# Turned one-hots kept in DRAM, and the right operand of the scores spread by TensorE

**Profile.** One profiled execution on the slowest core, in us unless ns is written; L12 is line 12 of the kernel. 1 busy time (PEld: TensorE's weight loads), 2 busy tenths in 40 slices (PEclk: granted clock), 3 DMA queues, 4 the chain that ended last, 5 costly groups with the idle time before them and its releaser, 6 DMA issues. The chain is left out here.

```text
span 3571.3 us, 122686 instructions
## 1 busy us (share of the span) xinstructions
PE 2845.4 (80%) x44164; PEld 2032.0 (57%) x44164; DVE 2064.7 (58%) x10857; ACT 1154.8 (32%) x5313; POOL 999.1 (28%) x1406
## 2 busy tenths in 40 slices
PE   8798677777777777777576697469997978997985
PEld 6555577777777777777433333245554644554653
DVE  4476666666666666666554544225654554654562
ACT  0133344444444444444222233101114631112651
POOL 0265000000000000000073000017863527882530
PEclk9899555555555555555598655786777986876997
DMA  0233000000000000000052000003321223331210
GB/s 11 85 103 91 1 0 0 0 0 0 0 0 0 0 0 0 0 0 0 18 161 80 18 0 12 23 28 88 91 77 37 61 62 90 92 91 29 60 42 8
DMA packets 121110, 130.09 MB, mean 36 GB/s; under 512 B 74403, under 2 KB 93015, under 8 KB 120551
## 3 DMA queue, kind: packets, MB, share of 16 engines
q0 software_dynamic: 87040, 87.83, 9.2%
q1 hardware_dynamic: 31714, 37.24, 3.5%
q10 hardware_dynamic: 2306, 4.41, 0.3%
HBM read 124.83 MB, written 3.84 MB: 36 GB/s over the span
## 5 line engine op out<-in xcount | busy, mean ns | idle before, releaser
L673 PE MATMUL lstm_ps_b<-lstm_h_hi,lstm_w_rec 128*128 128x1 f16 x7584 | 390.5, 167 | 285.8 <-DVE lstm_h_hi L774 285.8
L673 PEld LDWEIGHTS lstm_ps_b<-lstm_h_hi,lstm_w_rec 128*128 128x128 f16 x7584 | 300.2, 105 | 337.7 <-DVE lstm_h_hi L774 337.7
L819 POOL TENSOR_TENSOR l_h_all<-lstm_o_scaled,lstm_tanh_c 128x2 f32 x632 | 124.5, 197 | 1276.7 <-DVE lstm_h_hi L774 1276.7
L763 DVE SCALAR_TENSOR_TENSOR lstm_terms_a<-lstm_acted_a 128x4 f32<-128x4 f32 x632 | 103.3, 164 | 403.4 <-ACT lstm_acted_a L725 403.4
L673 PE MATMUL lstm_ps_a<-lstm_h_hi,lstm_w_rec 128*128 128x1 f16 x7584 | 334.4, 167 | 0.0
L725 ACT ACTIVATE lstm_acted_a<-lstm_ps_a 128x6 f32<-128x6 f32 x632 | 111.2, 176 | 653.6 <-PE lstm_ps_a L681 653.6
L673 PEld LDWEIGHTS lstm_ps_a<-lstm_h_hi,lstm_w_rec 128*128 128x128 f16 x7584 | 295.9, 105 | 0.0
L1698 POOL DMA_INDIRECT mess_rows<-table,mess_index x170 | 215.6, 1268 | 249.2 <-DVE mess_index L1786 233.8
L778 DVE SCALAR_TENSOR_TENSOR lstm_h_lo<-lstm_tanh_c,lstm_o_scaled,lstm_h_hi 128x1 f16<-128x1 f32 x1264 | 274.5, 217 | 0.0
L1409 POOL DMA_INDIRECT scores_left<-table,scores_index x170 | 210.8, 1240 | 190.6 <-DVE scores_index L1497 151.0
L1411 POOL DMA_INDIRECT scores_right<-table_r,scores_index x170 | 209.7, 1234 | 51.8 <-issue 37.8
(11 more groups left out here) (375 smaller groups left out, 8151.8 us busy)
## 6 DMA issues: line engine op xcount, KB each, us to landing
gin_attr<-edge_attr SPq DMA_DIRECT2D x85, 125.0 KB
sums_dst_row<-dst_row SPq DMA_DIRECT2D x17, 312.5 KB, 3.5
sums_prev_row<-prev_row SPq DMA_DIRECT2D x17, 312.5 KB, 4.4
scores_attr<-small_attr_t SPq DMA_DIRECT2D x170, 15.6 KB, 2.6
scores_left<-table,scores_index POOLq DMA_INDIRECT x170, 4.2
scores_right<-table_r,scores_index POOLq DMA_INDIRECT x170, 3.9
mess_rows<-table,mess_index POOLq DMA_INDIRECT x170, 4.1
sums_rows<-x_table,sums_index POOLq DMA_INDIRECT x85
```

The costliest lines, as they stand in the source:

```text
L673: ins = pe.matmul(out[:, at:at + 1], w_rec[:, k, part, m:m + P], h_hi[:, before, k:k + 1], start=False, stop=False, skip_group_check=True)
L763: return dve.scalar_tensor_tensor(out=terms[:], in0=acted[:, 0:2, :], scalar=1.0, in1=acted[:, 2:4, :], op0=ALU.add, op1=ALU.mult)
L819: pool.tensor_tensor(mem.h_all[:, :, bass.ds(t + u, 1)].rearrange("p k one -> p (k one)"), o_scaled[:, u, 0:3:2], tanh_c[:, u, 0:3:2], ALU ...
```

**Timings so far.**

| | before |
|---|---|
| time, median of 3 runs | 3561.0 us (3556.3 to 3564.91) |
| profiled execution, its own time | 3573.11 us |
| its span | 3571.3 us |
| TensorE busy | 2845.4 us (80%) |
| VectorE busy | 2064.7 us (58%) |
| ScalarE busy | 1154.8 us (32%) |
| GpSimd busy | 999.1 us (28%) |
| mean granted TensorE clock | 0.68 |

**Task.**

```python
# isomorphism layer: what is summed over the edges of each node
msg = jax.nn.relu(x[src] + edge_attr)
agg = jax.ops.segment_sum(msg, dst, num_segments=n)

# GATv2, computed twice in the fourth layer
xl = (x @ Wl).reshape(n, h, c)
xr = (x @ Wr).reshape(n, h, c)
ee = (ea_all @ We).reshape(-1, h, c)
z = jax.nn.leaky_relu(xl[s] + xr[d] + ee, 0.2)
score = jnp.einsum('ehc,hc->eh', z, att)
m = jax.ops.segment_max(score, d, num_segments=n)
ex = jnp.exp(score - m[d])
den = jax.ops.segment_sum(ex, d, num_segments=n)
alpha = ex / den[d]
out = jax.ops.segment_sum(alpha[:, :, None] * xl[s], d, num_segments=n)
```

**Change tried.** The isomorphism layer also turns each tile's one-hot on TensorE, copies it out with ScalarE and writes it to DRAM (125 x 625 float16 a tile). The score stage reads it back and forms the right operand on TensorE from a table of high and low float16 parts in SBUF; it gathers only the left rows, as two float16 parts of the same total size. The edge term becomes one float16 matmul on stacked parts. The message stage reads the turned one-hots in place of turning them.

```diff
 def gin_messages
         def _(sp):
+            def write(i, u):
+                sp.wait_ge(hot_out, i * (2 * U) + (2 * u + 4))
+                sp.dma_start(mem.node_hots[:, bass.ds((i * U + u) * N, N)], node_hot[:, u, :]).then_inc(written[u], 16)
...
         def _(act):
                     act.wait_ge(message_ready, t + u + (U + 1))
                     act.activation(parts[:, u, 0, :], message[:, u, :], ACT.Relu).then_inc(hi_ready, 1)
+                    act.wait_ge(hot_ready, 2 * t + (2 * u + 1))
+                    act.wait_ge(written[u], i * 16 + 16)
+                    act.activation(node_hot[:, u, 0:4 * Q], turned[:, 0, 0:4 * Q], ACT.Copy).then_inc(hot_out, 1)
+                    act.wait_ge(hot_ready, 2 * t + (2 * u + 2))
+                    act.activation(node_hot[:, u, 4 * Q:N], turned[:, 1, 0:Q], ACT.Copy).then_inc(hot_out, 1)
...
         def _(pe):
+                    pe.wait_ge(hot_out, 2 * t + (2 * u + 2))
+                    for c in range(NC):
+                        ins = pe.matmul(turned[:, c // 4, (c % 4) * Q:(c % 4 + 1) * Q], mem.dst_hot[:, bass.ds((t + u) * N + c * Q, Q)],
+                                        one[:], start=True, stop=True)
+                        if c >= NC - 2:
+                            ins.then_inc(hot_ready, 1)
                     pe.wait_ge(parts_ready, t + u + 1)
...
 def gat_scores
         def _(sp):
+                for p, span in enumerate(SPANS):
+                    sp.wait_ge(stacked[p], i + 1)
+                    for copy in range(3):
+                        sp.dma_start(attr[copy * EF:(copy + 1) * EF, span],
+                                     d["small_attr_t"][:, bass.ds(i * G + span.start, span.stop - span.start)]).then_inc(attr_in[p], 16)
                 for u in range(U):
-                    sp.wait_ge(z_ready, t + u + 1)
-                    sp.dma_start(attr[:, u, :], d["small_attr_t"][:, bass.ds((t + u) * Q, Q)]).then_inc(attr_in[u], 16)
+                    sp.wait_ge(z_ready, i * U + (u + 1))
+                    sp.dma_start(node_hot[:, u, :], mem.node_hots[:, bass.ds((i * U + u) * N, N)]).then_inc(hot_in[u], 16)
...
         def _(pool):
-                    pool.indirect_dma_start(left[:, u, :], None, mem.table,
-                                            bass.IndirectOffsetOnAxis(ap=index[:, u, 0:1], axis=0)).then_inc(left_in[u], 16)
-                    pool.indirect_dma_start(right[:, u, :], None, mem.table_r,
-                                            bass.IndirectOffsetOnAxis(ap=index[:, u, 1:2], axis=0)).then_inc(right_in[u], 16)
+                    pool.indirect_dma_start(left[:, u, :], None, mem.table_parts,
+                                            bass.IndirectOffsetOnAxis(ap=index[:, u:u + 1], axis=0)).then_inc(left_in[u], 16)
...
             def sum_up(tile, u, i):
-                pe.wait_ge(attr_in[u], i * 16 + 16)
+                z_sum = z[0:Q, slot[u], 0:F]
                 pe.wait_ge(act_ready, tile + 1)
-                pe.matmul(z[0:Q, slot[u], 0:F], attr[:, u, :], w_e[:], start=True, stop=False)
+                pe.wait_ge(hot_in[u], i * 16 + 16)
+                for c in range(NC):
+                    for part in range(2):
+                        pe.matmul(z_sum, node_hot[:, u, c * Q:(c + 1) * Q], right_parts[:, c, part, :],
+                                  start=(c == 0 and part == 0), stop=False)
+                if u in (0, 3):
+                    pe.wait_ge(stacked[u // 3], i + 2)
+                pe.matmul(z_sum, attr_stack[:, u * Q:(u + 1) * Q], w_e[:], start=False, stop=False)
                 pe.wait_ge(left_in[u], i * 16 + 16)
-                pe.matmul(z[0:Q, slot[u], 0:F], identity[0:Q, 0:Q], left[:, u, :], start=False, stop=False)
-                pe.wait_ge(right_in[u], i * 16 + 16)
-                pe.matmul(z[0:Q, slot[u], 0:F], identity[0:Q, 0:Q], right[:, u, :], start=False, stop=True).then_inc(z_ready, 1)
+                pe.matmul(z_sum, one[:], left[:, u, 0:F], start=False, stop=False)
+                pe.matmul(z_sum, one[:], left[:, u, F:2 * F], start=False, stop=True).then_inc(z_ready, 1)
...
 def gat_messages
+        def _(sp):
+            with sp.Fori(0, T // U) as i:
+                for u in range(U):
+                    sp.wait_ge(top_ready, i * U + (u + 1))
+                    sp.dma_start(node_hot[:, u, :], mem.node_hots[:, bass.ds((i * U + u) * N, N)]).then_inc(hot_in[u], 16)
...
-            def turn(tile):
+            def spread(i, u):
+                pe.wait_ge(hot_in[u], i * 16 + 16)
                 for c in range(NC):
-                    at = 512 if c == NC - 1 else c * Q
-                    ins = pe.matmul(turned[:, at:at + Q], mem.dst_hot[:, bass.ds(tile * N + c * Q, Q)], one[:], start=True, stop=True)
-                ins.then_inc(hot_ready, 1)
...
-            def copy_hot(tile, u):
-                act.wait_ge(hot_ready, tile + 1)
-                act.activation(hot[:, slot[u], 0:NC - 1, :], turned[:, 0:(NC - 1) * Q].rearrange("p (c e) -> p c e", c=NC - 1), ACT.Copy)
-                act.activation(hot[:, slot[u], NC - 1, :], turned[:, 512:512 + Q], ACT.Copy).then_inc(hot_out, 1)
...
```

More of the change, by code:

```diff
@@ L890, in gin_messages @@
         message, parts = ph.sb("message", [Q, U, F]), ph.sb("parts", [Q, U, 2, F], F16)
+        one, node_hot = ph.sb("one", [Q, Q], F16), ph.sb("node_hot", [Q, U, N], F16)
         low, high = ph.ps("low", [P, KF, 512]), ph.ps("high", [P, 512])
+        written = [ph.sem(f"written{u}") for u in range(U)]
+        turned = ph.ps("turned", [Q, 2, 512])
+        one_ready, hot_ready, hot_out = (ph.sem(n) for n in ("one_ready", "hot_ready", "hot_out"))
         REST = N - 512
@@ L901, in _, with load @@
         def _(sp):
-            with sp.Fori(0, T // U) as i:
-                t = i * U
-                for u in range(U):
-                    sp.wait_ge(message_ready, t + u + 1)
-                    sp.dma_start(attr[:, u, :], d["edge_attr"][:, bass.ds((t + u) * F, F)]).then_inc(loaded[u], 16)
+            def load(i, u):
+                sp.wait_ge(message_ready, i * U + (u + 1))
+                sp.dma_start(attr[:, u, :], d["edge_attr"][:, bass.ds((i * U + u) * F, F)]).then_inc(loaded[u], 16)
+            def write(i, u):
+                sp.wait_ge(hot_out, i * (2 * U) + (2 * u + 4))
+                sp.dma_start(mem.node_hots[:, bass.ds((i * U + u) * N, N)], node_hot[:, u, :]).then_inc(written[u], 16)
+            for u in range(U):
+                load(0, u)
+            with sp.Fori(1, T // U) as i:
+                for u in range(U):
+                    write(i - 1, u)
+                    load(i, u)
+            for u in range(U):
+                write(T // U - 1, u)
+            for u in range(U):
+                sp.wait_ge(written[u], (T // U + 1) * 16)
         @block.gpsimd
@@ L947, in _ @@
         def _(act):
+            act.activation(one[:], mem.identity[0:Q, 0:Q], ACT.Copy).then_inc(one_ready, 1)
+            act.sem_inc(hot_out, 2)
+            for u in range(U):
+                act.sem_inc(written[u], 16)
             with act.Fori(0, T // U) as i:
@@ L959, in _ @@
             pe.wait_ge(zeroed, 2)
+            pe.wait_ge(one_ready, 1)
             with pe.Fori(0, T // U) as i:
@@ L1343, in _, with gat_scores @@
                 ins.then_inc(added, 1)
-def gat_scores(nc, mem, d, w_e, att, scores, top):
+def gat_scores(nc, mem, d, right_parts, w_e_stack, att, scores, top):
     NEG = -1e30
@@ L1359, in gat_scores @@
     with Phase(nc, "scores") as ph:
-        left, right = ph.sb("left", [Q, U, F]), ph.sb("right", [Q, U, F])
-        index = ph.sb("index", [Q, U, 2], I32)
-        attr = ph.sb("attr", [EF, U, Q])
+        left = ph.sb("left", [Q, U, 2 * F], F16)
+        index = ph.sb("index", [Q, U], I32)
+        attr, attr_stack = ph.sb("attr", [3 * EF, U * Q]), ph.sb("attr_stack", [3 * EF, U * Q], F16)
+        node_hot = ph.sb("node_hot", [Q, U, N], F16)
+        w_e, one = ph.sb("w_e", [3 * EF, F], F16), ph.sb("one", [Q, Q], F16)
         fifth, act_z, weighted = (ph.sb(n, [Q, 3, F]) for n in ("fifth", "act_z", "weighted"))
+        SPANS = (slice(0, 3 * Q), slice(3 * Q, U * Q))
         slot = (0, 1, 2, 0, 1)
         last = ph.sb("last", [Q, T])
-        dst_row, prev_row = ph.sb("dst_row", [HEADS, G], I32), ph.sb("prev_row", [HEADS, G], I32)
-        begin = ph.sb("begin", [HEADS, G])
+        edge_dst = ph.sb("edge_dst", [HEADS, G + 1], I32)
+        prev_row, dst_row = edge_dst[:, 0:G], edge_dst[:, 1:G + 1]
+        begin = top[:, 0:G]
         own = ph.sb("own", [Q, U * HEADS])
@@ L1371, in gat_scores @@
         flags = ph.sb("flags", [Q, U, HEADS])
-        runs = ph.sb("runs", [HEADS, N])
-        some = begin[:, 0:N]
+        runs, some = running[:, 0:N], attr[0:HEADS, 0:N]
         identity = mem.identity
@@ L1379, in gat_scores @@
         gathers = ph.sem("gathers")
+        hot_in = [ph.sem(f"hot_in{u}") for u in range(U)]
         left_in = [ph.sem(f"left_in{u}") for u in range(U)]
```

(181 more changed lines are left out.)

6 lines of the change are left out of this document (3 added, 3 removed).

**After the run.** The edit saved 1.6% of the run time.

The changed kernel takes 3502.7 us (3494.78 to 3513.92) against 3562.48 us, a ratio of 0.9842 with an interval of 0.9821 to 0.9864. The gain is about 60 us where 115 us were forecast.

What follows compares the result with a forecast made beforehand. It took GpSimd's gathers to bound the scores and TensorE the messages. Scores -80, messages -58, isomorphism +20, tables and fill +3 summed to -115 us, giving 3445 us, range 3365 to 3525.

Steps and rivals of the forecast that it cites:

- the isomorphism layer, forecast to lose 20 us: Isomorphism layer: turns and copies move in once, with a 156 KB write a tile; +20 us.
- DMA gets fuller; from 1.6 to about 1.85 us: Isomorphism layer, time a tile: TensorE waits on ScalarE's copies and DMA, at 0.53 before, gets fuller.
- the new work of TensorE and ScalarE: Isomorphism layer: ScalarE goes from 0.4 to about 1.3 us and TensorE waits on its copies.
- Scores: Score stages: one gather goes, a tile falls from 3.03 to about 2.55 us over 85 tiles and two passes; -80 us.
- The mis-sized term: Score stages: one float16 matmul of 256 columns estimated at 0.14 us, thirteen at 1.85 us.
- TensorE nearly as full as GpSimd: Score stages before: GpSimd's gathers hold the chain, TensorE is nearly as full at a granted clock of 0.73.
- TensorE's clock might fall in the scores: Score stages: clock drops to half, a tile takes 4.6 us, +265 us there, kernel near 3790 us; slower overall 0.11.
- Messages: Message stages: five turning matmuls leave TensorE, an estimated 0.3 to 0.4 us a tile over 170 tiles; -58 us.
- Tables: Tables and fill: +3 us in the forecast sum.
- a milder fall of the clock in the scores: Score stages: a milder drop of TensorE's clock, kernel near 3500 us; no chance of its own, slower overall 0.11.

**Why the prediction was wrong by half.**

**The main cause.** The change gained about 60 us and not 115 because the isomorphism layer, forecast to lose 20 us, lost 111. The write of the turned one-hots, 125 partitions of 1250 B a tile, joined loads of 125 partitions, and such transfers share about five of the 16 DMA engines (29.1% of 16 is 4.7, at 97 GB/s). A tile has 128 KB of loads and 156 KB of writes. In the trace of before one table of 125 partitions was written at 99 GB/s, the end of the write included, and at 119 GB/s in its middle; at these rates a tile needs an estimated 2.4 to 2.9 us, and it took 2.84 us (241.6 / 85). With the same write split into 112 and 13 partitions the layer's messages fell from 241.6 to 166.7 us and the kernel from 3502.7 to 3442.4 us. Split by columns, which keeps 125 partitions, they took 263.6 us; issued by ScalarE on its own queue 220.0 us; with one partition written 143.9 us.

The Trainium skill, on its page "DMA: Bandwidth & Descriptors" (section "Why a DMA increments its semaphore by 16 and not by 1"), states that a transfer on the hardware queues is spread over the largest number of engines up to 16 that divides its slowest dimension, which makes 5 for 125 and 16 for 112. The 4.7 and 5.0 busy engines here agree. The Trainium skill says on the same page, under "Issuing engines are not separate DMA queues", that transfers end up on the same engines whoever issues them; the 29.3% of both queues together, against 29.1% of one, agree.

**The step that failed** is the one on the isomorphism layer: "DMA gets fuller; from 1.6 to about 1.85 us". It gave the 156 KB write no price of its own and took the DMA share of 0.53 for room. That share is a mean over 16 engines, and before the change the hardware queue's part of it already came to 4.0 engines (25.0%) of the about five that its transfers reach. The queues of the layer before, 1800 to 1915 us:

```profile
q0 software_dynamic: 9355, 9.41, 30.8%
q1 hardware_dynamic: 9473, 9.33, 25.0%
```

The forecast looked for the loss in the new work of TensorE and ScalarE; that work cost 13.4 us, and the write nearly 98 us.

**Scores: right direction, too small.** The forecast took them from 3.03 to about 2.55 us a tile; they take 2.29 us (194.4 / 85), and the two passes gained 137 us, not 80. The mis-sized term is the matmul of 256 float16 columns: estimated at 0.14 us from the message stage, it starts every 0.11 us in the timeline. A tile has thirteen of them, so that is some 0.4 us less. No run took this term by itself, and VectorE, busy 43.9 of 50 us, leaves little more to gain. The prediction also called TensorE nearly as full as GpSimd in the scores before; its row has TensorE busy 48.23 of 50 us and GpSimd 40.09, which is full only with the 0.3 us between two gathers. Both loads went down, so this did no harm. The prediction feared that TensorE's clock might fall in the scores; instead the stretch from 2600 to 2650 us was granted the full 2.4 GHz (1.00), where a stretch of the stage before the change had 0.73.

**Messages: right, as far as the trace shows.** Taking away the five matmuls that turn a one-hot was to give 0.3 to 0.4 us a tile; it gave 0.33 us (2.15 to 1.81), 55 us in all against 58, and TensorE is still busy 50.00 of 50 us at full clock.

**Tables: missed.** Three microseconds were allowed, and 19 were lost. Both tables are now written at the same time, from 2496.4 us on, and the next stage starts at 2511.6 us, 15.3 us later; before, only the second write stood open, and the next stage started 7.8 us after its issue. That is 7.5 of the 8.7 us that the first pass lost. The two writes together get about five engines (15.4% and 14.4%, 4.8). This was read from the trace, not tested by itself.

**What was luck.** The layer lost 91 us more than forecast and the tables 16, while the scores gained 57 more than forecast. Only that surplus, from a term sized wrongly the other way, kept the time inside the range. The time also lies near the 3500 us that the prediction gave to a milder fall of the clock in the scores, which did not happen.

**What to carry to other kernels.**

Read the DMA share by queue, and as a number of engines: multiply it by 16, and ask how many engines a transfer's partition count can reach before calling DMA half empty. Here a tile of 125 partitions written as 112 and 13 gained 60 us of 3500; but each further transfer costs the issuing engine, about 0.4 us where four a tile were issued, and splitting the loads and reads as well gained nothing. Such a share is the limit only where the work waits for it: in the scores the same queue shows 29.1% of 16 engines too, and splitting the reads of 125 partitions there changed a pass of 194 us by less than 3 us.

**What the runs showed of the hardware.**

Split by columns into two transfers, the same write was slower than whole, 263.6 against 241.6 us, at 5.0 engines: with smaller packets (29218 in place of 19586 for about as many bytes) a busy engine moved 18 GB/s and not 21 (21.29 MB in 240 us on 5.0 engines, 21.42 MB in 220 us on 4.7). SyncE's issue of a load took a median of 263 ns in the isomorphism layer before, 1235 ns with the whole write beside it, and 285 ns with the write split into 112 and 13. In the scores, where the queue shows 29.1% as well (2550 to 2700 us) but splitting the reads gained less than 3 us a pass, it took 264 ns:

```profile
L1438 SPq DMA_DIRECT2D scores_node_hot<-node_hots x170: 262/264/504, 2516.1 to 3177.3; - x170
```

So in this kernel the slow issue told the stage that the DMA engines held back from the one that they did not, and the mean DMA share, 0.46 and 0.50, did not tell them apart.
